# A fused image and text embedding kernel: the last affine map and the transpose of the text rows are made per batch inside the fusion turns

## The chip, the cores and the metric

One core of a Trainium2 chip runs the whole program. The metric is the device time of one execution in microseconds (us), less is better; of several runs the median is given.

## What is computed

For each of 64 batches an image is cut into 196 patches and projected to 192 numbers a patch, and 77 text tokens go through a two-layer encoder; the class token, the patches and the text rows make a sequence of 274 rows. On it follow a causal linear attention with a gate and a mixture of 16 experts. The end of the text encoder is what is at stake here: each layer ends in a batch normalization, whose statistics run over all batches and positions, so that the last one can only be applied when the last batch is through.

```python
def batchnorm(x, gamma, beta):
    mean = jnp.mean(x, axis=(0, 1))
    var = jnp.var(x, axis=(0, 1))
    return (x - mean) * jax.lax.rsqrt(var + EPS) * gamma + beta
...
    t = batchnorm(h + o, g1, b1)
    h = batchnorm(t + (t @ Wf + bf), g2, b2)     # last of the text encoder, twice
...
h = jnp.concatenate([image_tokens, text], axis=1)  # 197 + 77 rows of 192
h = h + attention(layernorm(h))
h = h + experts(layernorm(h))
```

## The kernel before

Three phases follow one another, each a block of its own, in which every engine has one list of instructions in program order; a new block begins when all engines have ended the one before.

**text_phase** makes the image rows (written to a DRAM tensor) and the text encoder. The text lives transposed in the tile `h` (tile name t_h in the profile): the 192 features on the partitions (128 in the first half, 64 in the second), 64 x 77 positions in the free dimension. At the end of a layer a loop over 16 steps of four batches computes `t + t @ Wf + bf` with its statistics; `affine` (lines 585 to 596, VectorE and one GpSimd instruction) then turns the statistics into a scale and a shift for each feature, `aff2`. After the last layer comes a stage of its own, called the **turning stage** below: ScalarE applies `aff2` to four batches at a time into `tb` (lines 369 and 371), TensorE transposes each batch with two transposes against the identity (lines 514 and 515; one of 128 features, one of 64), and VectorE copies the result to `txt` (line 625), which holds the text rows of all 64 batches with the positions on the partitions.

**fusion_phase** begins with GpSimd memsets (lines 777 to 789), the loads of the weights and a wait of all engines for these. Then come 68 turns, written out without a loop (`turns`), as a pipeline in which one turn works on up to five batches: part a begins batch i, part b1 works on batch i-1, b2 and c on batches i-2 and i-3 (their counters in the code are one lower), d on i-4. Each engine takes the parts of a turn in an order written out by hand, in its own `turn` function:

- ScalarE: the copy of the text rows from `txt` into the sequence tile `h` (line 857, part a); four pairs of Exp and Relu that empty the PSUM banks of the queries and keys (lines 863 and 864, `qk_read`); the state copy (line 867); values, gate and others; the layer norm of batch i (line 889); the transposed rows.
- TensorE: `queries_keys`; `counts` (lines 1025 and 1028); `attend` (line 926), two groups g of two heads r, where the first matmul of each (g, r) waits for its `qk_read`; `states` (951); `values_gate` (977); `turned` on the rows for the router (lines 912 and 913, into the PSUM banks B[1] and B[2]); `keys_turned` (938); `numerators` (1010 and 1015); the router (1058); the transposes of the attention output (1065, also into B[1] and B[2]); `turned` on the layer norm; the output projection (1084).
- VectorE: statistics, feature maps and masks (1122, 1116), the normalized rows (1147, 1156), then for batch i the sum of image rows and position (1168), the wait for `text_ready` and the row statistics (1172); slots, the attention's denominators (1206), and so on.

**moe_phase** gathers the rows by expert and runs the experts.

Of the kernel before, what the change touches and what calls it, by code (L numbers as in the profile page):

```python
# [27 lines left out]
LAYERS = 2  # L28
HHALF = TH * TXT // 2
GATHERS = 4  # L30
FCOL = 4 * TXT
# [3 lines left out]
FSTEPS = BATCH // 4  # L35
# [62 lines left out]

def text_phase(nc, io, txt, ident, image_dram, sems):

    with ExitStack() as ctx:
        S = Scope(nc, ctx, "t")
        S.sem = lambda name: sems.sem(f"t_{name}")
        h = S.sb("h", [128, 2, BATCH * TXT])
        ids = S.sb("ids", [TXT, BATCH], I32)
# [30 lines left out]
        aff1 = S.sb("aff1", [128, 2, 2])  # L136
        aff2 = S.sb("aff2", [128, 2, 2])
        tb = S.sb("tb", [128, 2, 2, FCOL])
# [26 lines left out]
        t_ready, f_ready, u_made, u_ready = S.sem("t_ready"), S.sem("f_ready"), S.sem("u_made"), S.sem("u_ready")  # L165
        y_ready, y_turned, y_stored = S.sem("y_ready"), S.sem("y_turned"), S.sem("y_stored")
        dve_chain, passed_dve, passed_pool = S.sem("dve_chain"), S.sem("passed_dve"), S.sem("passed_pool")
# [117 lines left out]
        def _(act):  # L285
# [59 lines left out]
            for layer in range(LAYERS):  # L345
# [10 lines left out]
                with act.Fori(0, FSTEPS // 2) as j:  # L356
                    for par in range(2):
# [5 lines left out]
                                       scale=aff1[0:D1, 0, 1:2], bias=aff1[0:D1, 1, 1:2]).then_inc(t_ready, 1)  # L363
            act.wait_ge(aff2_ready, LAYERS + 1)
            with act.Fori(0, FSTEPS // 2) as j:
                for par in range(2):
                    q = 2 * j + par
                    act.wait_ge(y_stored, 4 * q + 4)
                    act.activation(tb[:, par, 0, :], h[:, 0, ds(q * FCOL, FCOL)], ACT.Identity,
                                   scale=aff2[:, 0, 0:1], bias=aff2[:, 1, 0:1])  # L370
                    act.activation(tb[0:D1, par, 1, :], h[0:D1, 1, ds(q * FCOL, FCOL)], ACT.Identity,
                                   scale=aff2[0:D1, 0, 1:2], bias=aff2[0:D1, 1, 1:2]).then_inc(y_ready, 1)
            for q in range(2):
# [3 lines left out]
        def _(pe):  # L377
# [115 lines left out]
            for layer in range(LAYERS):  # L493
# [6 lines left out]
                with pe.Fori(0, FSTEPS // 2) as j:  # L500
                    for par in range(2):
# [5 lines left out]
                        pe.matmul(ps_s[0:D1, 2 + par, 0:FCOL], wf[:, 1, D0:D], hi, start=False, stop=True).then_inc(f_ready, 1)  # L507
            with pe.Fori(0, FSTEPS // 2) as j:
                for par in range(2):
                    pe.wait_ge(y_ready, 2 * j + par + 1)  # L510
                    for k in range(4):
                        t = slice(k * TXT, (k + 1) * TXT)
                        pe.wait_ge(y_stored, 8 * j + 4 * par + k + 7)
                        pe.transpose(ps_s[0:TXT, k % 2, 0:D0], tb[:, par, 0, t], ident[:])
                        pe.transpose(ps_s[0:TXT, k % 2, D0:D], tb[0:D1, par, 1, t], ident[0:D1, 0:D1]).then_inc(y_turned, 1)

        @block.vector
        def _(dve):
# [10 lines left out]
            dve.sem_inc(u_made, 2)  # L529
            dve.sem_inc(y_stored, 8)  # L530
            dve.wait_ge(loaded, 16 * LOADS)
# [66 lines left out]
            for layer in range(LAYERS):  # L598
# [21 lines left out]
                affine(aff2, FSTEPS, 3, 2 * layer + 2, aff2_ready)  # L620
            with dve.Fori(0, BATCH // 2) as j:
                for par in range(2):
                    b = 2 * j + par
                    dve.wait_ge(y_turned, b + 1)
                    dve.tensor_copy(txt[:, ds(b, 1), :], ps_s[0:TXT, par, 0:D]).then_inc(y_stored, 1)

# [5 lines left out]

def fusion_phase(nc, io, out, txt, ident, image_dram, rows_dram, table_dram, run, sems):

    with ExitStack() as ctx:
        S = Scope(nc, ctx, "f")
        S.sem = lambda name: sems.sem(f"f_{name}")
        image = S.sb("image", [CH, 2, 2, D])
        posb = S.sb("pos_bias", [CH, 2, D])  # L640
        bias = S.sb("bias", [CH, 2, D])
# [60 lines left out]
        at_done = [S.sem("at_done0"), S.sem("at_done1")]  # L702
        kt_turned, kt_ready, st_done, st_ready = S.sem("kt_turned"), S.sem("kt_ready"), S.sem("st_done"), S.sem("st_ready")
        rows_out = [S.sem("rows_out0"), S.sem("rows_out1")]
        slots_out = [S.sem("slots_out0"), S.sem("slots_out1")]
# [141 lines left out]
        def _(act):  # L847
            act.wait_ge(made, MADE)

            def turn(i, p4, a, b1, b2, c, d):  # L850
                p2 = p4 % 2
                if a:

                    if not isinstance(i, int) or i >= 4:
                        act.wait_ge(l_ready, i - 3)
                        act.wait_ge(base_ready, i - 3)
                    act.activation(h[0:TXT, p4, 2, :], txt[:, ds(i, 1), :].rearrange("p b n -> p (b n)"), ACT.Copy).then_inc(text_ready, 1)
                if b1:
                    q = 1 - p2
                    for n in range(4):  # L860
                        act.wait_ge(qk_done, 4 * (i - 1) + n + 1)
                        act.wait_ge(fm, 4 * (i - 1) + n + 1)
                        act.activation(e_sb[:, n, :], B[3 + n][:, 0:SEQ], ACT.Exp)  # L863
                        act.activation(r_sb[:, n, :], B[3 + n][:, 0:SEQ], ACT.Relu).then_inc(qk_read, 1)
                if b2:
                    act.wait_ge(st_done, i - 1)
                    act.activation(st[:], B[0][:, 0:4 * (AD + 1)].rearrange("p (g n e) -> p g n e", g=2, n=2), ACT.Copy).then_inc(st_ready, 1)
# [36 lines left out]
        def _(pe):  # L904
# [127 lines left out]
            def turn(i, p4, a, b1, b2, c, d):  # L1032
# [4 lines left out]
                if d:  # L1037
                    counts(i - 4)
                if b2:
                    if c and not b1:  # L1040
                        pe.wait_ge(h2_ready, i - 2)
                    attend(i - 2, p2, projected=b1)
                    states(i - 2, p2)
                if b1:
                    values_gate(i - 1, q2, attended=b2)
                if c:
                    pe.wait_ge(normed, i - 2)
                    turned(rt[:, q2, :, :], B[1], B[2]).then_inc(nT_turned, 1)
                if b1:
# [3 lines left out]
                if c:  # L1053
# [6 lines left out]
                    mm.then_inc(lg_done, 1)  # L1060
                if b2:
                    pe.wait_ge(o_ready, i - 1)
                    for k in range(2):
                        for n in range(NC_):
                            mm = pe.transpose(B[1 + k][:, C_OFF[n]:C_OFF[n] + C_LEN[n]],
                                              o[0:C_LEN[n], 2 * n + k, :, :].rearrange("p h e -> p (h e)"),
                                              ident[0:C_LEN[n], 0:C_LEN[n]])
                    mm.then_inc(oT_turned, 1)
# [477 lines left out]
def build(nc, io, out):  # L1546
    with ExitStack() as ctx:
# [15 lines left out]
        with ExitStack() as texts:  # L1563
            txt = Scope(nc, texts, "g").sb("txt", [TXT, BATCH, D])
            text_phase(nc, io, txt, ident, image_dram, S)
            fusion_phase(nc, io, out, txt, ident, image_dram, rows_dram, table_dram, run, S)
        moe_phase(nc, io, out, ident, rows_dram, table_dram, run, S)
# [83 lines left out]
```

## Time and profile before

| | us |
|---|---|
| median of 3 runs (lowest, highest) | 3015.7 (3015.11, 3016.75) |
| the profiled execution | 3015.01 |
| its span, first to last instruction | 3013.1 |
| text phase, turning stage included | 0 to 913.0 |
| of it the turning stage | 863.4 to 913.0 |
| start of the fusion phase (memsets, loads) | 913.3 to 926.6 |
| fusion turns and their end, then the experts | from 926.6 |

| engine | busy us | share of the span |
|---|---|---|
| TensorE (PE) | 2732.9 | 91% |
| VectorE (DVE) | 1729.8 | 57% |
| GpSimd (POOL) | 1393.5 | 46% |
| ScalarE (ACT) | 1052.8 | 35% |

The share over the whole span is a mean over stages with different limits, so the stages are to be read one by one. PEld is the weight load of TensorE, which can run beside a matmul. In a timeline a row that says x24 is a merged row of 24 instructions: its first number is the start of the first, its second the time until the last ends, and a short idle time inside is not shown as such. What stands in square brackets is the idle time of the engine before the row and what ended it. L857 is line 857.

### The profile page before, as it was taken

What the parts mean: (1) busy time and instruction counts of PE and PEld (TensorE: products, weight loads), DVE (VectorE), ACT (ScalarE), POOL (GpSimd) and SP (SyncE); (2) the same over time, 40 slices, a digit from 0 to 9 for tenths busy, and PEclk for the clock granted to TensorE, in tenths of its full rate; (3) what the DMA queues carried; (4) which work ended last, traced back from release to release, by engine and by line L of the source; (5) the groups of instructions that cost most, each with busy time, mean ns of one, the idle gap of its engine ahead of it and who ended that gap; (6) DMA issues with size and microseconds to landing.
All of it is one profiled execution on the core that took longest, in us unless ns stands there. A gap on an engine that the chain in (4) does not pass through costs nothing. (4 is left out here: it accounts for less than half of the span.)

```text
span 3013.1 us, 84969 instructions
## 1 busy us (share of the span) xinstructions
PE 2732.9 (91%) x31030; PEld 2324.9 (77%) x31031; DVE 1729.8 (57%) x4832; ACT 1052.8 (35%) x2759; POOL 1393.5 (46%) x2080
## 2 busy tenths in 40 slices
PE   8998887888796999999999999999929999999998
PEld 8997775677544777777777877777728988889888
DVE  2107886687652777777777777777742322223222
ACT  1115554555432444444444444444301111111111
POOL 4403432234302566666666666666634444444443
PEclk9999999999876999999999999999959999999999
DMA  7870000000001111111111111111145655555553
GB/s 228 263 217 1 0 0 1 2 0 0 1 0 37 33 44 43 43 44 43 41 37 43 43 44 43 43 44 44 37 161 181 197 174 175 176 182 194 177 174 107
DMA packets 148144, 249.84 MB, mean 83 GB/s; under 512 B 47151, under 2 KB 111662, under 8 KB 147624
## 3 DMA queue, kind: packets, MB, share of 16 engines
q1 hardware_dynamic: 86168, 101.61, 11.5%
q10 hardware_dynamic: 35360, 99.89, 10.5%
q0 software_dynamic: 26352, 44.60, 4.3%
q8 instruction: 192, 3.15, 0.5%
q14 instruction: 72, 0.59, 0.1%
HBM read 185.05 MB, written 65.69 MB: 83 GB/s over the span
## 5 line engine op out<-in xcount | busy, mean ns | idle before, releaser
L1345 POOL DMA_INDIRECT out<-m_ob,m_ids x153 | 158.4, 1036 | 384.2 <-DVE m_ob L1521 379.5
L1444 PE MATMUL m_y<-m_wo,m_hidT 128*128 x1836 | 324.0, 327 | 0.7 <-DVE m_ob L1521 0.7
L1444 PEld LDWEIGHTS m_y<-m_wo,m_hidT 128*128 128x128 f32 x1836 | 294.9, 191 | 1.1 <-issue 1.0
L1427 PE MATMUL m_u<-m_xa,m_wi 128*128 128x128 f32 x1836 | 239.4, 282 | 32.4 <-issue 30.9
L1509 DVE TENSOR_SCALAR m_hidT<-m_u 128x384 f32<-128x384 f32 x153 | 85.4, 558 | 318.9 <-PE m_u L1433 318.9
L1427 PEld LDWEIGHTS m_u<-m_xa,m_wi 128*128 128x128 f32 x1836 | 232.9, 198 | 34.7 <-issue 34.7
L1379 ACT ACTIVATE m_hidT<-m_u 128x384 f32<-128x384 f32 x153 | 75.0, 490 | 515.5 <-PE m_u L1433 515.5
L829 POOL DMA_INDIRECT expert_table<-f_tid_i,f_slot x192 | 193.5, 1008 | 58.6 <-issue 53.4
L838 POOL TENSOR_SCALAR f_ob<-f_rt 99x192 f32<-99x192 f32 x192 | 155.2, 818 | 92.0 <-DVE f_rt L1235 91.9
L977 PE MATMUL f_quad<-f_wv,f_xT 128*99 128x256 f32 (+1 forms) x768 | 196.8, 391 | 0.0
L560 DVE TENSOR_REDUCE t_top<-t_scores 77x12 f32<-77x924 f32 x128 | 138.8, 1085 | 95.0 <-PE t_scores L432 95.0
L1337 POOL DMA_INDIRECT m_rows<-token_rows,m_ids x153 | 155.0, 1013 | 77.6 <-issue 50.4
L815 POOL TENSOR_TENSOR f_rs<-f_ve,f_minus_half 99x3 f32<-99x3 f32 x64 | 55.1, 861 | 280.8 <-DVE f_ve L1180 280.8
L1521 DVE SCALAR_TENSOR_TENSOR m_ob<-m_y,m_rows 128x192 f32<-128x192 f32 x153 | 64.0, 418 | 197.2 <-PE m_y L1444 197.2
L863 ACT ACTIVATE f_e<-f_quad 128x274 f32<-128x274 f32 x256 | 103.2, 403 | 197.8 <-PE f_quad L968 197.8
L569 DVE RECIPROCAL t_inv<-t_k_bank 128x77 f32<-128x77 f32 (+1 forms) x128 | 112.5, 879 | 87.5 <-PE t_k_bank L451 87.0
L1015 PE MATMUL f_quad<-f_va,f_at 128*99 128x65 f32 x1536 | 150.0, 255 | 0.0
L977 PE MATMUL f_quad<-f_wg,f_xT 128*99 128x192 f32 (+1 forms) x768 | 146.6, 331 | 0.0
L1433 PE MATMUL m_u<-m_xr,m_wi 64*128 64x128 f32 x1836 | 146.1, 293 | 0.0
L562 DVE TENSOR_TENSOR t_lowered<-t_scores,t_top 77x924 f32<-77x924 f32 x128 | 142.9, 1116 | 4.4
L1015 PEld LDWEIGHTS f_quad<-f_va,f_at 128*99 128x99 f32 x1536 | 141.1, 169 | 4.4
L977 PEld LDWEIGHTS f_quad<-f_wv,f_xT 128*99 128x99 f32 (+1 forms) x768 | 116.0, 164 | 36.3 <-issue 16.5
(246 smaller groups left out, 6822.7 us busy)
## 6 DMA issues: line engine op xcount, KB each, us to landing
m_wi<-in_wi ACTq DMA_DIRECT2D x153, 576.0 KB
t_patches<-in_patches SPq DMA_DIRECT2D x49, 768.0 KB, 5.4
token_rows<-f_rt SPq DMA_DIRECT2D x64, 150.0 KB
token_rows<-f_rt SPq DMA_DIRECT2D x64, 148.5 KB
image_rows<-t_image ACTq DMA_DIRECT2D x49, 192.0 KB, 5.5
f_image<-image_rows SPq DMA_DIRECT2D x128, 73.5 KB
m_wo<-in_wo SPq DMA_DIRECT2D x1, 9216.0 KB, 25.8
token_rows<-f_rt SPq DMA_DIRECT2D x64, 116.7 KB
```

The costliest lines, as they stand in the source:

```text
L560: dve.tensor_reduce(out=top[:, par, :, :], in_=s, axis=AX.X, op=ALU.max).then_inc(topped, 1)
L562: dve.tensor_tensor(lowered[:, par, :, :, :], s, top[:, par, :, :].unsqueeze(3).to_broadcast(wide), ALU.subtract).then_inc(lower_done, 1)
L569: dve.reciprocal(inv[:, par:1 + 2 * par, :], d_ps[:, par:1 + 2 * par, :]).then_inc(inverted, 1)
L829: pool.indirect_dma_start(out=table_dram, out_offset=bass.IndirectOffsetOnAxis(ap=slot[rows, p2, n:n + 1], axis=0), in_=tid_i[rows, p2, n: ...
L838: mm = pool.tensor_scalar(ob[:, q, n, :], rt[:, q, n, 0:D], rt[:, q, n, 2 * D:2 * D + 1], None, ALU.mult)
L977: return pe.matmul(B[3 + bank][0:CH, col:col + width], xT[rows, p2, level, C_OFF[cc]:C_OFF[cc] + CH], w[rows, level, :], start=start, stop ...
L1015: mm = pe.matmul(to(n, g, r), at[:, 2 * g + r, C_OFF[n]:C_OFF[n] + CH], va[:, p2, n, 2 * g + r, :], start=False, stop=True, skip_group_che ...
L1337: pool.indirect_dma_start(out=g[:, p, :], out_offset=None, in_=rows_dram, in_offset=bass.IndirectOffsetOnAxis(ap=idt[:, p:p + 1], axis=0), ...
L1345: pool.indirect_dma_start(out=out.rearrange("b t n -> (b t) n"), out_offset=bass.IndirectOffsetOnAxis(ap=idt[:, p:p + 1], axis=0), in_=ob[ ...
L1427: pe.matmul(ps_u[f // HC][:, c * TILE:(c + 1) * TILE], wi[:, w, f * 128:(f + 1) * 128], xa[:], start=(c == 0), stop=False, skip_group_chec ...
L1433: mm = pe.matmul(ps_u[half][:, c * TILE:(c + 1) * TILE], wi[rows, w, F + c * 128:F + (c + 1) * 128], xr[rows, :], start=False, stop=(c == ...
L1444: mm = pe.matmul(ps_y[:, 0:D], hidT[:, par, f, :], wo[:, ds(e, 1), f, :].rearrange("p e n -> p (e n)"), start=(f == 0), stop=(f == FC - 1))
```

## The change

The turning stage goes away, with its semaphores: text_phase ends when `aff2` is written. The transposed text tile `h` is now made by the caller under the name `txt` and stays resident (128 partitions, 2 x 4928 numbers) in place of the turned rows; `aff2` is handed on as `txt_aff`. In the fusion turns, for each of the 64 batches, ScalarE maps the batch's 77 columns into a small tile `tx` at the start of its turn (two instructions with a scale and a bias per partition, the second on 64 partitions), TensorE makes the two transposes between `counts` and `attend` into the first 77 partitions of bank B[1], and ScalarE copies them into the sequence tile after its four pairs of Exp and Relu, where before it copied from `txt` at the start of the turn. TensorE waits for that copy (`text_ready`) before the bank is written again.

```diff
 text_phase, ScalarE, TensorE, VectorE: the stage is taken out
-            act.wait_ge(aff2_ready, LAYERS + 1)
-            with act.Fori(0, FSTEPS // 2) as j:
-                for par in range(2):
-                    q = 2 * j + par
-                    act.wait_ge(y_stored, 4 * q + 4)
-                    act.activation(tb[:, par, 0, :], h[:, 0, ds(q * FCOL, FCOL)], ACT.Identity, ...
-                    act.activation(tb[0:D1, par, 1, :], h[0:D1, 1, ds(q * FCOL, FCOL)], ACT.Identity, ...
...
-                        pe.transpose(ps_s[0:TXT, k % 2, 0:D0], tb[:, par, 0, t], ident[:])
-                        pe.transpose(ps_s[0:TXT, k % 2, D0:D], tb[0:D1, par, 1, t], ident[0:D1, 0:D1]).then_inc(y_turned, 1)
...
-                    dve.tensor_copy(txt[:, ds(b, 1), :], ps_s[0:TXT, par, 0:D]).then_inc(y_stored, 1)
+            dve.wait_ge(aff2_ready, LAYERS + 1)
 fusion_phase, ScalarE
                 if a:
-
-                    if not isinstance(i, int) or i >= 4:
-                        act.wait_ge(l_ready, i - 3)
-                        act.wait_ge(base_ready, i - 3)
-                    act.activation(h[0:TXT, p4, 2, :], txt[:, ds(i, 1), :]..., ACT.Copy).then_inc(text_ready, 1)
+                    if i >= 1:
+                        act.wait_ge(tx_turned, i)
+                    act.activation(tx[:, 0, :], txt[:, 0, i * TXT:(i + 1) * TXT], ACT.Identity, scale=txt_aff[:, 0, 0:1], bias=txt_aff[:, 1, 0:1])
+                    act.activation(tx[0:D1, 1, :], txt[0:D1, 1, i * TXT:(i + 1) * TXT], ACT.Identity,
+                                   scale=txt_aff[0:D1, 0, 1:2], bias=txt_aff[0:D1, 1, 1:2]).then_inc(tx_made, 1)
                 if b1:
...
+                if a:
+                    act.wait_ge(tx_turned, i + 1)
+                    if i >= 4:
+                        act.wait_ge(l_ready, i - 3)
+                        act.wait_ge(base_ready, i - 3)
+                    act.activation(h[0:TXT, p4, 2, :], B[1][0:TXT, 0:D], ACT.Copy).then_inc(text_ready, 1)
 fusion_phase, TensorE
                 if d:
                     counts(i - 4)
+                if a:
+                    pe.wait_ge(tx_made, i + 1)
+                    pe.transpose(B[1][0:TXT, 0:D0], tx[:, 0, :], ident[:])
+                    pe.transpose(B[1][0:TXT, D0:D], tx[0:D1, 1, :], ident[0:D1, 0:D1]).then_inc(tx_turned, 1)
                 if b2:
...
                 if c:
                     pe.wait_ge(normed, i - 2)
+                    if a:
+                        pe.wait_ge(text_ready, i + 1)
                     turned(rt[:, q2, :, :], B[1], B[2]).then_inc(nT_turned, 1)
...
                 if b2:
+                    if a and not c:
+                        pe.wait_ge(text_ready, i + 1)
                     pe.wait_ge(o_ready, i - 1)
```

## Rows read from the trace of the kernel before

**Rows 1.** Busy us by stage: length, PE, PEld, DVE, ACT, POOL, granted clock, DMA, GB/s.

```profile
863.60:913.20 49.60, 47.53 (x128) 25.96 (x128) 22.64 (x64) 18.72 (x32) 0.00 (x0) 0.50 0.00 0
913.20:926.60 13.40, 0.00 (x0) 0.00 (x0) 0.00 (x0) 0.01 (x1) 13.23 (x18) 0.50 0.44 131
1300.00:1319.20 19.20, 18.63 (x184) 15.28 (x183) 15.01 (x53) 8.38 (x25) 12.24 (x17) 1.00 0.16 43
```

**Rows 2.** Timeline around the turning stage: start us, us, engine, line, idle before.

```profile
863.25 0.16 DVE L596 TENSOR_TENSOR t_aff<-t_vecs,t_shift 128x2 f32<-128x2 f32 x1
...
912.68 0.35 DVE L625 COPY g_txt<-t_scores 77x192 f32 x1 [0.39 <-PE t_scores L515]
...
913.32 0.53 POOL L777 MEMSET f_pad_ids<- 128x513 int32 x1 [50.50 <-POOLq L101]
...
926.59 0.36 ACT L857 ACTIVATE f_h<-g_txt 77x192 f32<-77x192 f32 x1 [18.18 <-POOL f_tid L789]
...
930.60 0.56 DVE L1168 TENSOR_TENSOR f_h<-f_image,f_pos_bias 99x384 f32<-99x384 f32 x1 [2.78 <-DMA f_image<-image_rows]
```

**Rows 3.** Timeline of TensorE inside the turning stage, one batch and the next.

```profile
905.05 0.49 PE L514 MATMUL t_scores<-g_ident,t_tb 128*77 128x128 f32 x1
905.48 0.39 PE L515 MATMUL t_scores<-g_ident,t_tb 64*77 64x64 f32 x1
905.79 0.49 PE L514 MATMUL t_scores<-g_ident,t_tb 128*77 128x128 f32 x1
```

**Rows 4.** Timeline of TensorE in one fusion turn.

```profile
1522.13 0.29 PE L1028 MATMUL f_bank<-f_hot,f_ones 99*99 99x16 bf16 x3
...
1528.68 0.30 PE L912 MATMUL f_bank<-g_ident,f_rt 99*128 99x99 f32 x1
...
1529.21 0.62 PE L938 MATMUL f_bank<-g_ident,f_qk 128*99 128x128 f32 x4
1529.76 0.92 PE L1010 MATMUL f_quad<-f_st,f_qk 64*99 64x65 f32 x16
```

**Rows 5.** Timeline inside attend, narrow windows; the last row is a late turn's.

```profile
1522.93 0.35 PE L926 MATMUL f_quad<-f_qk 64*99 64x99 f32 x2
...
1523.24 0.33 PE L926 MATMUL f_quad<-f_qk 64*99 64x99 f32 x2
...
1522.34 1.50 PEld L926 LDWEIGHTS f_quad<-f_qk 64*99 64x99 f32 x24
...
2178.69 1.13 PEld L926 LDWEIGHTS f_quad<-f_qk 64*99 64x99 f32 x24 [1.40 <-DVE f_h L1244]
```

**Rows 6.** Timeline of ScalarE in the same turn.

```profile
1517.27 0.35 ACT L857 ACTIVATE f_h<-g_txt 77x192 f32<-77x192 f32 x1
1520.14 0.40 ACT L863 ACTIVATE f_e<-f_quad 128x274 f32<-128x274 f32 x1 [2.52 <-PE f_quad L968]
...
1522.77 0.42 ACT L864 ACTIVATE f_r<-f_quad 128x274 f32<-128x274 f32 x1
1524.88 0.39 ACT L867 ACTIVATE f_st<-f_bank 128x260 f32<-128x260 f32 x1 [1.69 <-PE f_bank L951]
```

**Rows 7.** Timeline of VectorE in the same turn.

```profile
1523.24 1.59 DVE L1116 TENSOR_TENSOR f_at<-f_quad,f_mask 99x548 f32<-99x548 f32 x2 [0.16 <-PE f_quad L926]
...
1528.24 0.88 DVE L1172 BATCH_NORM_STATS2 f_st<-f_h 99x6 f32<-99x192 f32 x3
...
1532.96 0.17 DVE L1206 TENSOR_SCALAR f_den<-f_quad 99x12 f32<-99x12 f32 x1 [1.88 <-PE f_quad L1015]
```

**Rows 8.** Groups by line: operation, shapes, count, busy us, mean ns of one, idle before.

```profile
L889 ACT ACTIVATE f_ln<-f_h,f_nb,f_rs 99x192 f32<-99x192 f32 x192 | 91.2, 538 | 36.3 <-POOL f_nb L819 36.3
...
L319 ACT ACTIVATE t_v<-t_q_bank 77x192 f32<-77x192 f32 x128 | 34.7, 321 | 66.3 <-PE t_q_bank L419 66.2
...
L360 ACT ACTIVATE t_tb<-t_h,t_aff 128x308 f32 x32 | 20.6, 642 | 57.1 <-DVE t_h L612 44.4 <-DVE t_aff L596 12.7
```

**Rows 9.** Busy us by stretch at the start of the fusion turns, as rows 1.

```profile
936.00:944.00 8.00, 7.02 (x20) 4.14 (x22) 1.34 (x3) 2.42 (x7) 0.00 (x0) 0.50 0.00 0
952.00:957.00 5.00, 4.07 (x14) 2.15 (x12) 0.44 (x1) 1.17 (x4) 0.00 (x0) 0.50 0.00 0
```

More of the change, by code:

```diff
@@ L96, in sem, with text_phase @@
         return self.ctx.enter_context(self.nc.semaphore(f"{self.prefix}_{name}"))
-def text_phase(nc, io, txt, ident, image_dram, sems):
+def text_phase(nc, io, h, aff2, ident, image_dram, sems):
     with ExitStack() as ctx:
@@ L103, in text_phase @@
         S.sem = lambda name: sems.sem(f"t_{name}")
-        h = S.sb("h", [128, 2, BATCH * TXT])
         ids = S.sb("ids", [TXT, BATCH], I32)
@@ L136, in text_phase @@
         aff1 = S.sb("aff1", [128, 2, 2])
-        aff2 = S.sb("aff2", [128, 2, 2])
         tb = S.sb("tb", [128, 2, 2, FCOL])
@@ L165, in text_phase @@
         t_ready, f_ready, u_made, u_ready = S.sem("t_ready"), S.sem("f_ready"), S.sem("u_made"), S.sem("u_ready")
-        y_ready, y_turned, y_stored = S.sem("y_ready"), S.sem("y_turned"), S.sem("y_stored")
         dve_chain, passed_dve, passed_pool = S.sem("dve_chain"), S.sem("passed_dve"), S.sem("passed_pool")
@@ L363, in _ @@
                                        scale=aff1[0:D1, 0, 1:2], bias=aff1[0:D1, 1, 1:2]).then_inc(t_ready, 1)
-            act.wait_ge(aff2_ready, LAYERS + 1)
-            with act.Fori(0, FSTEPS // 2) as j:
-                for par in range(2):
-                    q = 2 * j + par
-                    act.wait_ge(y_stored, 4 * q + 4)
[L369 to L372, printed above, removed]
             for q in range(2):
@@ L507, in _ @@
                         pe.matmul(ps_s[0:D1, 2 + par, 0:FCOL], wf[:, 1, D0:D], hi, start=False, stop=True).then_inc(f_ready, 1)
[L508 to L513, printed above, removed]
-                        pe.transpose(ps_s[0:TXT, k % 2, 0:D0], tb[:, par, 0, t], ident[:])
-                        pe.transpose(ps_s[0:TXT, k % 2, D0:D], tb[0:D1, par, 1, t], ident[0:D1, 0:D1]).then_inc(y_turned, 1)
         @block.vector
@@ L529, in _ @@
             dve.sem_inc(u_made, 2)
-            dve.sem_inc(y_stored, 8)
             dve.wait_ge(loaded, 16 * LOADS)
@@ L620, in _, with fusion_phase @@
                 affine(aff2, FSTEPS, 3, 2 * layer + 2, aff2_ready)
[L621 to L624, printed above, removed]
-                    dve.tensor_copy(txt[:, ds(b, 1), :], ps_s[0:TXT, par, 0:D]).then_inc(y_stored, 1)
+            dve.wait_ge(aff2_ready, LAYERS + 1)
 def carry(engine, sem):
     engine.sem_inc(sem, 1)
-def fusion_phase(nc, io, out, txt, ident, image_dram, rows_dram, table_dram, run, sems):
+def fusion_phase(nc, io, out, txt, txt_aff, ident, image_dram, rows_dram, table_dram, run, sems):
     with ExitStack() as ctx:
@@ L639, in fusion_phase @@
         image = S.sb("image", [CH, 2, 2, D])
+        tx = S.sb("tx", [128, 2, TXT])
         posb = S.sb("pos_bias", [CH, 2, D])
@@ L703, in fusion_phase @@
         kt_turned, kt_ready, st_done, st_ready = S.sem("kt_turned"), S.sem("kt_ready"), S.sem("st_done"), S.sem("st_ready")
+        tx_made, tx_turned = S.sem("tx_made"), S.sem("tx_turned")
         rows_out = [S.sem("rows_out0"), S.sem("rows_out1")]
@@ L852, in turn @@
                 if a:
-                    if not isinstance(i, int) or i >= 4:
-                        act.wait_ge(l_ready, i - 3)
-                        act.wait_ge(base_ready, i - 3)
-                    act.activation(h[0:TXT, p4, 2, :], txt[:, ds(i, 1), :].rearrange("p b n -> p (b n)"), ACT.Copy).then_inc(text_ready, 1)
+                    if i >= 1:
[3 more added lines that the diff above has]
+                                   scale=txt_aff[0:D1, 0, 1:2], bias=txt_aff[0:D1, 1, 1:2]).then_inc(tx_made, 1)
                 if b1:
@@ L1563, in build @@
         with ExitStack() as texts:
-            txt = Scope(nc, texts, "g").sb("txt", [TXT, BATCH, D])
-            text_phase(nc, io, txt, ident, image_dram, S)
-            fusion_phase(nc, io, out, txt, ident, image_dram, rows_dram, table_dram, run, S)
+            txt = Scope(nc, texts, "g").sb("txt", [128, 2, BATCH * TXT])
+            txt_aff = Scope(nc, texts, "g").sb("txt_aff", [128, 2, 2])
+            text_phase(nc, io, txt, txt_aff, ident, image_dram, S)
+            fusion_phase(nc, io, out, txt, txt_aff, ident, image_dram, rows_dram, table_dram, run, S)
         moe_phase(nc, io, out, ident, rows_dram, table_dram, run, S)
```

## The prediction

> **What bounds the kernel now.** The views were read in this order: the busy times by stage, the timeline around the stage that goes, then one fusion turn engine by engine, and last, in very narrow windows, the place of that turn where the new work is put. The stages are laid end to end, each in a block of its own, so a stage's length counts in full unless something else ran in its shadow. In the turning stage TensorE is busy 47.53 of 49.60 us at half the granted clock, VectorE and ScalarE less than half of it, GpSimd not at all, and no DMA moves anything [rows 1]: it hides nothing of another stage. A fusion turn is a TensorE turn: 18.63 of 19.20 us busy at full clock, while ScalarE has 8.38 and VectorE 15.01 [rows 1]. So the reader is to see two things: the stage that goes is pure path, and what is added to TensorE in a turn is on the path too, unless TensorE is waiting near that place. Whether it is, the merged rows do not say; rows 5 do.
>
> **What goes.** The scale and shift are written at 863.25 + 0.16 = 863.41; the last copy of the turning stage ends at 912.68 + 0.35 = 913.03, and GpSimd's first memset of the fusion phase starts 0.29 later, after 50.5 us of idling at the block's end [rows 2]. Nothing in the fusion phase's start needs the turned rows: it is memsets and loads of weights, bound by 13.23 us of GpSimd work [rows 1]. The whole of it, SP's loads and the image loads queued behind them included, moves forward by 913.03 - 863.41 = **49.6 us**. The program's code after that is the same up to the turns.
>
> **What is added on ScalarE.** Two maps per batch in place of one copy at the same place, and one copy from PSUM later. A map has scale and bias from columns of a tile; such instructions take 538 ns for 192 columns and 642 ns for 308 [rows 8], about 0.9 ns a column, so some 0.43 us for 77 columns and 0.86 for the two, where 0.35 stood. They begin at about 1517.3 and end by 1518.2; the next instruction, the first Exp, starts at 1520.14 after 2.52 us of waiting for TensorE [rows 6]. Cost nothing; without that wait it would be 0.5 a turn. The copy from PSUM (0.32 for the same shape [rows 8]) stands after the last Relu, which ends at 1523.19, and before the state copy, which now waits 1.69 us for TensorE [rows 6]: nothing again. Queued behind the new wait for the transposes is that state copy, and TensorE's numerators wait for it; the transposes end near 1522.6, before the last Relu, so the wait is over when it is reached.
>
> **Who gets the text later.** `text_ready` came at 1517.6 and will come at about 1523.6. VectorE needs it before the row statistics at 1528.24 [rows 7]; TensorE before the router transposes at 1528.68 [rows 4]. Both have more than 4.5 us left. The copy's waits for older batches were satisfied a turn before at the old place and are easier at the new one. In turn 0 the chain is map, transposes, copy from 926.59 on: 0.86 + 0.74 + 0.32, with semaphores some 2.2 us, so 928.8; VectorE's sum of the image starts only at 930.60, held by the image DMA [rows 2]. Nothing.
>
> **What is added on TensorE.** Two transposes per batch between `counts` and `attend`. The trace of before has the very instructions only at half clock: the pair has a pitch of 905.79 - 905.05 = 0.74 us there, 0.43 for the first and 0.31 for the second [rows 3]; halved, 0.37, the upper end. At full clock the nearest rows are four transposes of 128 columns, 0.55 from the first start to the next line's start [rows 4], some 0.11 to 0.14 each; half as many columns give 0.06, so 0.17 to 0.20. What lies between these ends: at half clock a transpose like the four would have a pitch of some 0.28, and the stage's first has 0.43. The stage alternates between 128 and 64 active rows, twice a pair, and I put the 0.15 down to that. In the turn that change comes once already, between `counts` (99 rows) and `attend` (64), and the pair only moves it between its own two transposes. I take 0.21 us, nearer the lower end, and keep 0.16 to 0.37. It can't be below nothing: TensorE is never idle before `attend` in a full turn.
>
> **What hides it.** Inside `attend` the second group begins at 1522.93 with head r = 0 (two passes by 1523.03), but its partner r = 1, which in the first group starts beside r = 0, starts at 1523.24 [rows 5]. It waits for its `qk_read`, the last Relu, 1522.77 + 0.42 = 1523.19 [rows 6]: 0.05 before. In the late turn, where no Relu is awaited, the same 24 weight loads take 1.13 us where the full turn takes 1.50 [rows 5]. So TensorE waits some **0.31 us** in each full turn for ScalarE's chain of four pairs, which hangs on `queries_keys`, ahead of the new transposes. The same gap of 0.21 between these two starts stands in all 61 full turns, the `attend` of 999.4 to that of 2161.4 us; one of them is shown. Transposes put before `attend` move its first group, not its end: 0.21 of 0.31 are used, and the turn stays as long as it is. With 0.37 the rest is 0.06 x 61 = 3.7 us. If this cover were gone, the pair would cost 64 x 0.21 = 13.4 us. What does move is the first mask on VectorE, which waits 0.16 for that first group [rows 7]: VectorE runs some 0.2 later until the denominators, where it waits 1.88 us for TensorE [rows 7]. In the first two or three turns the clock is low in part [rows 9] and the pair costs up to 0.74; there is no `attend` yet in turn 1, and in turns 2 and 3 its wait is longer. I put 0.5 us for turn 1.
>
> **The sum.** Against the profiled execution: 3015.0 - 49.6 + 0 x 64 + 0.5 = **2965.9 us**, say 2966. The median of the runs is 0.7 above that execution, less than any term left open.
>
> **The rivals.** (1) **The pair is on the path.** If the wait inside `attend` moves with the pair (for instance because the Relu chain is delayed by the new instructions on ScalarE) or the pair is dearer than 0.31, each turn grows: 64 x 0.21 to 64 x 0.37, so 13.4 to 23.7 us, 2979 to 2990. Against it: the maps sit in 2.52 us of idle time. For it: the cover is only 0.31 us, the pair's price at full clock is not in the trace.
>
> (2) **The start of the turns loses the clock.** TensorE idles longer before the turns, and the clock's steps in the first turns may fall elsewhere. The stretches 936 to 944 and 952 to 957 ran at 0.50 [rows 9], the stretches between and after them to 972 mostly at full. If some 21 us of full-clock work there ran at half, it would cost 21 us: 2987. If the two slow stretches ran at full, it would give back (8 + 5) / 2 = 6.5: 2959.
>
> (3) **Slower: the new transposes take the clock down in every turn.** The turning stage, in which TensorE did nothing but transposes, ran at 0.50 from end to end although it was busy 47.53 of 49.60 us [rows 1]; a full turn ran at 1.00. If the pair, beside the small matmuls of `counts`, made the clock fall in each turn, the work after it would take double. It decides from 49.6 / 64 = 0.78 us of work per turn: `attend` alone (1.6 us) at half clock makes 64 x 1.6 = 102 us more, 3068. Against it: the turn has two runs of transposes of about 1 us each already, one of them 1528.68 to 1529.76 [rows 4], and the clock stays at 1.00.
> The Trainium skill, "TensorE: Matmul & The Clock Gate", Part 4: PE-mode transpose, says that transposes in PE mode do not count as activity for the clock gate. The turning stage agrees with it; by that rule alone a transpose is a hole in each turn, and the time would be this rival's.
>
> (4) **The stage's time does not go away**, because the block's end or the fusion's start is held by something else (a load, an instruction fetch): the time stays within 0.2% of 3015. The profile shows no DMA and no GpSimd work in that stage [rows 1].
>
> **How the numbers follow.** The forecast, 2960 to 2971, has 0.76; (1) 0.13; (2) on its slow side 0.05; (3) 0.03; (4) 0.03. The likeliest gives 2966. The range runs from 2960 (the start's clock luck) to 2982, which takes in the lower part of (1), a pair of up to 0.56 us with the cover kept, and leaves out less than 2 in 10. About 0.2%, 6 us, is what a measurement of this kernel can tell from no change; so faster 0.94, same 0.03, slower 0.03.
>
> **What would show it.** Right: the first memset of the fusion phase some 0.3 us after the last write of the scale and shift; the distance of one `attend` to the next unchanged at 19.37 us within 0.05; the gap inside `attend` shrunk from 0.21 to nearly nothing; the Exp still waiting for TensorE; the full turns at clock 1.00. Wrong: a turn longer by 0.2 or more with the gap gone (the pair dearer than thought) or with the gap still there (the Relu moved), a clock below 1.00 in the turns, or a pause between the blocks. That the pair itself costs less than 0.31 between `counts` and `attend` is the point on which the forecast stands.

## The result: 2925.6 us, 40 us below the forecast

| | us |
|---|---|
| before, median of the runs beside it (lowest, highest) | 3015.55 (3015.11, 3016.75) |
| after, median of 4 runs (lowest, highest) | 2925.6 (2924.98, 2927.1) |
| ratio after to before, 95% interval | 0.9702 (0.9685, 0.9719) |
| span of the profiled execution, before and after | 3013.1 and 2923.2 |
| forecast, and its range | 2966 (2960 to 2982) |

The sign was right and the time lay below the range. The two traces were laid side by side at marks that both have (starts, us):

| stretch | before | after | difference | forecast |
|---|---|---|---|---|
| start to the last write of scale and shift | 863.25 | 864.27 | +1.0 | 0 |
| that write to the fusion phase's first memset | 50.07 | 5.14 | -44.9 | -49.6 |
| that memset to the first `attend` | 45.80 | 44.04 | -1.8 | +0.5 |
| first `attend` to the 63rd of 64 | 1202.32 | 1200.65 | -1.7 | 0 |
| that `attend` to the experts' first down matmul (`m_y`) | 112.49 | 112.48 | 0.0 | 0 |
| first to last down matmul of the experts | 730.80 | 688.22 | **-42.6** | 0 |
| the rest | 8.4 | 8.4 | 0.0 | 0 |
| sum | | | -90 | -49.1 |

So nearly half of the gain comes from a phase that the change does not touch, some 1360 us behind the stage that went, and the stage that went gave back 5 us less than its length. The +1.0 of the first row is no effect: in the runs below that write starts anywhere from 862.1 to 865.7.

**The block's end.** Timeline of after (start us, us, engine, line, operation, idle before), which answers to [rows 2]:

```profile
863.16 0.69 POOL L279 TENSOR_TENSOR t_rstd<-t_var_eps,t_minus_half 128x2 f32<-128x2 f32 x1 [48.14 <-DVE t_var_eps L568]
...
864.27 0.16 DVE L574 TENSOR_TENSOR g_txt_aff<-t_vecs,t_shift 128x2 f32<-128x2 f32 x1
...
869.41 0.53 POOL L753 MEMSET f_pad_ids<- 128x513 int32 x1 [5.56 <-POOLq L101]
```

The memset does not follow the write by 0.3 us, as forecast, but by 5. It names GpSimd's own sequencer (POOLq) as releaser. For line 101, the block's end, the two traces have these rows (durations in ns, then the start), before first and after second; the other engines' entries of after stand below it:

```profile
L101 POOLq DRAIN  x1: 6043/6043/6043, 862.1 to 862.1; - x1
```

```profile
L101 ACTq DRAIN  x1: 734/734/734, 856.3 to 856.3; - x1
L101 PEldq DRAIN  x1: 2243/2243/2243, 857.4 to 857.4; - x1
L101 POOLq DRAIN  x1: 6043/6043/6043, 863.1 to 863.1; - x1
L101 DVEq DRAIN  x1: 17/17/17, 864.7 to 864.7; - x1
```

DRAIN is the instruction with which each engine's list of a block ends in these traces. GpSimd's last work in the text phase is the `pow` for the last root. The drain stands in the profile from the start of that `pow` (0.04 us ahead of it) for 6.04 us and ends 5.32 us behind the `pow`'s end, in both kernels, and the new block waits for it. In before it ended at 868.1, early in the turning stage and unseen; after, nothing covers it. The end of the fusion phase has another, of 6.43 us in both kernels (before 2224.7 to 2231.1, with no other engine busy), which the change leaves as it is.

**The turn.** TensorE around the pair, ScalarE in the same turn, and the costs by line (count, busy us, mean ns), which answer to [rows 4 to 8]:

```profile
1513.52 0.29 PE L1010 MATMUL f_bank<-f_hot,f_ones 99*99 99x16 bf16 x3
1513.66 0.31 PE L1023 MATMUL f_bank<-g_ident,f_tx 128*77 128x128 f32 x1
1513.91 0.28 PE L1024 MATMUL f_bank<-g_ident,f_tx 64*77 64x64 f32 x1
1513.92 1.47 PE L908 MATMUL f_quad<-f_qk 64*99 64x99 f32 x24
1515.31 0.92 PE L933 MATMUL f_bank<-f_va,f_kt 99*64 99x65 f32 x24
...
1508.67 0.44 ACT L831 ACTIVATE f_tx<-g_txt,g_txt_aff 128x77 f32<-128x77 f32 x1
1509.01 0.44 ACT L832 ACTIVATE f_tx<-g_txt,g_txt_aff 64x77 f32<-64x77 f32 x1
1511.53 0.40 ACT L839 ACTIVATE f_e<-f_quad 128x274 f32<-128x274 f32 x1 [2.09 <-PE f_quad L950]
...
1514.17 0.42 ACT L840 ACTIVATE f_r<-f_quad 128x274 f32<-128x274 f32 x1
1514.44 0.34 ACT L846 ACTIVATE f_h<-f_bank 77x192 f32<-77x192 f32 x1
1516.28 0.39 ACT L849 ACTIVATE f_st<-f_bank 128x260 f32<-128x260 f32 x1 [1.50 <-PE f_bank L933]
...
L831 ACT ACTIVATE f_tx<-g_txt,g_txt_aff 128x77 f32<-128x77 f32 x64 | 28.0, 438 | 25.7 <-POOL f_tid L765 25.6
L846 ACT ACTIVATE f_h<-f_bank 77x192 f32<-77x192 f32 x64 | 21.5, 336 | 1.0 <-PE f_bank L1024 1.0
```

From the last start of `counts` to the first of `attend` the median of 50 full turns went from 0.122 to 0.301 us, and the second head of `attend`, whose passes ran 0.007 us behind those of the first, now runs 0.059 behind them: 0.18 and 0.05 more, so the pair costs 0.23 us. From the last start of `counts` to the first of `states` it is 1.698 us in both kernels: all of it is hidden. The turn is 19.367 us in both. The two maps end long before the Exp, which still waits 2.09 us for TensorE; the copy follows the last Relu, and the state copy still waits 1.50.

**Clock and stages.** Busy us by stretch (length; PE, PEld, DVE, ACT, POOL; granted clock, DMA share, GB/s) of after, which answer to [rows 1, 9]: the block's end, the way to the first `attend`, a turn, and one iteration of the experts' loop. Below, before from its memset to its first `attend`.

```profile
864.40:869.40 5.00, 0.00 (x0) 0.00 (x0) 0.03 (x1) 0.00 (x0) 0.00 (x0) 0.50 0.00 0
869.40:914.00 44.60, 18.87 (x89) 11.76 (x90) 8.38 (x29) 13.69 (x38) 15.72 (x24) 0.65 0.20 59
1300.00:1319.20 19.20, 18.63 (x187) 15.47 (x185) 14.75 (x53) 9.17 (x26) 12.26 (x17) 1.00 0.16 43
2385.20:2466.60 81.40, 81.40 (x686) 77.05 (x685) 25.98 (x73) 13.71 (x37) 36.91 (x36) 1.00 0.58 190
```

```profile
913.30:959.10 45.80, 18.98 (x72) 11.81 (x74) 8.39 (x29) 11.15 (x30) 15.72 (x24) 0.59 0.20 57
```

Five microseconds in which every engine stands still are what an uncovered drain looks like. The full turn is at clock 1.00, as before.

**The experts.** The waits of TensorE in that phase of before, two stretches of its timeline on both sides of a pause, and the stretches by clock:

```profile
PE m_u L1427 <- issue: 30.9, 6, 5.3
...
2432.40 2.12 PE L1444 MATMUL m_y<-m_wo,m_hidT 128*128 x12
...
2439.87 2.90 PE L1427 MATMUL m_u<-m_xa,m_wi 128*128 128x128 f32 x12 [5.35 <-issue]
...
2439.80:2443.20 3.40, 3.33 (x20) 3.14 (x22) 0.00 (x0) 0.00 (x0) 0.00 (x0) 0.55 0.03 5
2443.20:2521.00 77.80, 77.80 (x659) 73.59 (x656) 24.90 (x69) 13.34 (x35) 33.83 (x33) 1.00 0.59 188
```

In the experts' phase of after the same view has one row:

```profile
PE m_y L1434 <- DVE m_ob L1511: 0.7, 1, 0.7
```

Before has six pauses of 5.0 to 5.35 us in which TensorE waits for nothing that the profile shows, one at each jump back of the experts' loop (an iteration of before takes 88.4 to 88.8 us from branch to branch, of after 81.5). They are 30.9 us. Around the end of each the granted clock is at 0.50 (1.2 GHz) for 3.4 or 6.8 us, partly within the pause, and the matmuls behind it run at that level. Some 22 us at 0.50 lie behind the six pauses; half of that, 11, is nearly all of the other 11.7 of the 42.6, so I put these down to it. That the pauses have to do with the fetching of instructions is read from the page's list of DMA queues (packets, MB, share), before first:

```profile
q8 instruction: 192, 3.15, 0.5%
```

```profile
q8 instruction: 139, 2.28, 0.4%
```

### The profile page after: what moved, and what is told of

It reads as the page before. It is cut to its first block and busy times, and to the rows that moved or that the text cites. A ratio compares the mean times of both kernels' runs of the same rounds, so it can differ in the third digit from the quotient of the medians.

```text
span 2923.2 us, 84708 instructions
## 1 busy us (share of the span) xinstructions
PE 2669.7 (91%) x31030; PEld 2286.9 (78%) x31031; DVE 1701.1 (58%) x4768; ACT 1074.1 (37%) x2855; POOL 1394.8 (48%) x2080
## 5 line engine op out<-in xcount | busy, mean ns | idle before, releaser
L1417 PE MATMUL m_u<-m_xa,m_wi 128*128 128x128 f32 x1836 | 231.1, 276 | 1.6 <-ACT m_xa L1373 1.6
L1417 PEld LDWEIGHTS m_u<-m_xa,m_wi 128*128 128x128 f32 x1836 | 225.9, 193 | 2.2 <-issue 2.2
```

Source lines behind the costliest of these rows:

```text
L1417: pe.matmul(ps_u[f // HC][:, c * TILE:(c + 1) * TILE], wi[:, w, f * 128:(f + 1) * 128], xa[:], start=(c == 0), stop=False, skip_group_chec ...
```

## The experiments

Theory A: the pauses hang on where the loop starts in the list, and the change removed them by moving it. Rival B: they hang on the work (the stage, the rows' placement). For the turn: theory C, the wait inside `attend` hides the pair; rival D, the pair is not what matters there. For the block's end: theory E, GpSimd's drain holds the memset; rival F, the drain takes its time whenever the others are done.

The place of the loop is moved with semaphore increments on TensorE that nobody waits for, ahead of the loop. They are not free, and their cost is told apart from the pauses by the experts' own length.

**32 increments, kernel before.**

```diff
+            for _ in range(32):
+                pe.sem_inc(padded, 1)
```

> The kernel before with 32 semaphore increments ahead of TensorE's loop of the experts and nothing else. Theory (place of the code): TensorE's instructions are fetched in blocks of 256 (16 KB), the loop of 1615 instructions touches 8 of them where it began before and 7 where it begins after the change, 16 instructions further modulo 256; 32 further it touches 7 too, so the six pauses of 5.1 us vanish with their low clock: 3015 - 42.6 = about 2973 us. Rival (the gain in the experts came with the data layout or the missing stage): 3015 us, the pauses stay.

2971.8 us (ratio 0.9853, 0.9834 to 0.9873). The experts take 688.23 us, with no pause. The turning stage and all data are as before, so B falls: 32 idle instructions are worth 43 us.

**112 and 240 increments, kernel after** (the same edit with other numbers).

> The changed kernel with 112 semaphore increments ahead of the same loop. Theory (place of the code): the loop begins 112 instructions further in its block, still 7 blocks: 2925 to 2927 us, no pauses. Rival (any shift breaks a lucky place): up to 2968 us.

2938.76 us (0.9744, 0.9724 to 0.9763); experts 688.22, no pause.

> The changed kernel with 240 semaphore increments ahead of the same loop, which puts it at the same place modulo 256 as in the kernel before. Theory (place of the code): 8 blocks, the six pauses come back: 2925.6 + 42.6 = about 2968 us. Rival (data layout or missing stage): 2926 us, no pauses. Rival (the increments themselves cost): 2926 + 12 = 2938 us without pauses.

2958.39 us (0.9809, 0.9789 to 0.9829); experts 688.22, no pause. What both take more than after (13 and 33 us) is mostly the increments themselves, which the first expectation had left out: from the 63rd `attend` to the experts' first down matmul it is 10.6 and 30.6 us longer. Another 3.3 are the clock at the start of the turns (next section). The second was meant to bring the pauses back, by the place of the loop's start in a block of 256 (its number modulo 256, **place** below): 203, as in before. It didn't, so either the rule was wrong or the count was off by a few.

**200 increments, kernel after.**

> The changed kernel with 200 semaphore increments on TensorE ahead of the experts' loop (they cost about 0.14 us each, 25 to 28 us). Theory, the six pauses hang on where the loop of 1615 instructions starts within a fetched block of 256 instructions: of the places tried so far, 203 (before) pauses, 235 and 219, 75, 203 (240 more, counted to within a few instructions), 39 do not; if the count is off by a few instructions, the loop touches one block more for starts in the 79 places below the boundary, and 163 lies in the middle of them: six pauses of about 5.1 us, experts 730 us instead of 688.2, time about 2994 to 2998. Rival, not the place within a block but something else (the place in a larger buffer, the length of the code ahead): no pauses, experts 688.2, time about 2951 to 2955.

2977.33 us, one run. The pauses are back in a kernel without the turning stage, shorter than before's. Waits of TensorE in the experts' phase, and the page's queue row:

```profile
PE m_u L1420 <- issue: 13.0, 6, 2.3
PE m_u L1426 <- issue: 1.6, 3, 0.5
...
q8 instruction: 193, 3.16, 0.5%
```

Experts 711.2 us, in place of the expected 730: six pauses of 2.0 to 2.3 us and not of 5.1, and three short ones behind them, with the clock at 0.50 behind three only. Pauses and clock (10 us at 0.50) make some 20 of the 23 us more; the other 3 stay open. The 193 packets are again 54 more than the 139 of the run with 140 increments below. So the place in a block does decide, and the count has to be off by at least one between the two kernels.

**8 increments, kernel before.**

> The kernel before with 8 semaphore increments on TensorE ahead of the experts' loop. 200 increments in the changed kernel (place 163) brought six pauses of 2.0 to 2.3 us; before (203) has 5.0 to 5.35; 235 and the later 203, which by that must lie just across a boundary, have none. Theory, the loop start of before lies within a few instructions below the end of a fetched block, so that both that block and the next are missing at the jump back: 8 more instructions carry it across, no pauses, experts 688.2 us, 2969 to 2973 us. Rival, the boundary lies between 8 and 32 instructions on: the pauses stay, experts 730 us, about 3016.

2973.02 us (0.9860, 0.9843 to 0.9878); experts 688.22, no pause; TensorE's waits there and the queue row:

```profile
PE m_u L1430 <- ACT m_xa L1384: 1.1, 1, 1.1
PE m_y L1447 <- DVE m_ob L1524: 0.7, 1, 0.7
...
q8 instruction: 138, 2.26, 0.4%
```

Eight instructions that do nothing take 43 us off the kernel before. By the rule, its loop starts at most 8 instructions short of a boundary. The increments themselves cost nothing here, nor did the 32: from the 63rd `attend` to the first down matmul it is 112.2 and 112.4 us, as in before.

**140 and 168 increments, kernel after**, for the other end of the bad places.

> The changed kernel with 140 semaphore increments ahead of the experts' loop, place 103. The loop's 1615 instructions are six blocks of 256 and 79 more, so that starts in the last 79 places below the boundary at about 204 touch one block more: places from about 125 on. Theory: 103 lies outside, no pauses, experts 688.2 us, about 2945 us. Rival, the stretch of bad places is wider than 79 (a place up to the next one tried without pauses, 75): six pauses, experts over 705 us, 2960 or more.

2944.25 us, one run; experts 688.22, no pause, as expected.

> The changed kernel with 168 semaphore increments, place 131, just inside the stretch of 79 places that the theory counts from about 125 to 203. Theory: six pauses of about 2 us or less, experts 700 to 712 us, about 2960 to 2975 us. Rival, the stretch is narrower and does not come from the loop's length: no pauses, experts 688.2, about 2949.

2953.45 us, one run; experts 693.6, one pause of 3.8 us, at the first jump back, and one iteration fetched anew (148 packets, 9 more). This is neither of the two expectations. TensorE's waits there:

```profile
PE m_u L1420 <- issue: 3.8, 1, 3.8
```

All places together, with the run that each comes from (the number of increments; in the run without the pair, next, the list is shorter):

| place | 39 (no pair) | 75 (after + 112) | 103 (after + 140) | 131 (after + 168) | 163 (after + 200) | 203 (before) | 203 (after + 240) | 211 (before + 8) | 219 (after) | 235 (before + 32) |
|---|---|---|---|---|---|---|---|---|---|---|
| pauses | 0 | 0 | 0 | 1 of 3.8 | 6 of 2.2 | 6 of 5.1 | 0 | 0 | 0 | 0 |

The bad places begin between 103 and 163 and end between 203 and 211. 1615 is six blocks and 79 instructions, so a loop that starts in the last 78 places ahead of a boundary touches one block more than otherwise; a stretch of that length that ends near 204 fits all places but the half-bad 131, which would lie just inside it. That the room for fetched blocks is too small for that one block more is argued from this, not shown, and so is the reason why the pause is longest close to the boundary (there the first block and the next one are both needed at once).

**No pair from batch 4 on, kernel after**; the text rows of those batches are not transposed.

```diff
                     pe.wait_ge(tx_made, i + 1)
-                    pe.transpose(B[1][0:TXT, 0:D0], tx[:, 0, :], ident[:])
-                    pe.transpose(B[1][0:TXT, D0:D], tx[0:D1, 1, :], ident[0:D1, 0:D1]).then_inc(tx_turned, 1)
+                    if i < 4:
+                        pe.transpose(B[1][0:TXT, 0:D0], tx[:, 0, :], ident[:])
+                        pe.transpose(B[1][0:TXT, D0:D], tx[0:D1, 1, :], ident[0:D1, 0:D1]).then_inc(tx_turned, 1)
+                    else:
+                        pe.sem_inc(tx_turned, 1)
```

> The changed kernel without the two transposes in batches 4 to 63 (a semaphore increment in their place; the text columns of these batches are left over from older work, so the output is not the reference's). Theory (the pair lies in TensorE's wait for the last Relu): the turn stays at 19.37 us, the gap inside attend is back to 0.21, total 2925 to 2927 us. Rival (the pair is on the path and something else paid it back): 60 x 0.24 = 14 us less, 2911 us.

2927.76 us (0.9712, 0.9695 to 0.9728). The turn is 19.367 and the gap inside `attend` is back at 0.212: 60 pairs taken away give nothing (the time is 2 us longer, at the start of the turns: next section). The pair is fully hidden.

**The pair twice.**

```diff
                     pe.transpose(B[1][0:TXT, 0:D0], tx[:, 0, :], ident[:])
+                    pe.transpose(B[1][0:TXT, D0:D], tx[0:D1, 1, :], ident[0:D1, 0:D1])
+                    pe.transpose(B[1][0:TXT, 0:D0], tx[:, 0, :], ident[:])
                     pe.transpose(B[1][0:TXT, D0:D], tx[0:D1, 1, :], ident[0:D1, 0:D1]).then_inc(tx_turned, 1)
```

> The changed kernel with the pair of transposes done twice in every batch (the second time the same again). If the wait inside `attend` hides the pair and about 0.03 us of that cover is left (gap 0.026 after, 0.212 before), a second pair of some 0.24 us is not hidden: the turn grows from 19.367 by 0.2 to 0.3 us, the gap stays near zero, and the run takes 61 x 0.2 to 0.3 = 12 to 18 us more than the changed kernel, 2938 to 2944 us. Rival, there is other slack behind `attend` that takes it up: the turn stays at 19.37 and the time at 2925 to 2929. Rival, transposes weigh on the clock: a granted clock under 1.00 in full turns and over 2960 us.

2947.73 us (0.9772, 0.9756 to 0.9788), 22 us more than after, somewhat above the expectation. The turn is 19.700. TensorE around the two pairs:

```profile
1508.12 0.29 PE L1010 MATMUL f_bank<-f_hot,f_ones 99*99 99x16 bf16 x3
1508.26 0.31 PE L1023 MATMUL f_bank<-g_ident,f_tx 128*77 128x128 f32 x1
1508.50 0.28 PE L1024 MATMUL f_bank<-g_ident,f_tx 64*77 64x64 f32 x1
1508.71 0.33 PE L1025 MATMUL f_bank<-g_ident,f_tx 128*77 128x128 f32 x1
1508.97 0.28 PE L1026 MATMUL f_bank<-g_ident,f_tx 64*77 64x64 f32 x1
1508.98 1.33 PE L908 MATMUL f_quad<-f_qk 64*99 64x99 f32 x24
```

The second pair moves the first start of `attend` by 0.472 us and the turn by 0.333; `attend` gets shorter by the 0.139 between. So 0.14 us of cover was left, not 0.03: the gap between two starts of `attend` had shown only part of the wait. With the 0.23 of the first pair the cover is 0.37. (Some 2 of the 22 us are again the start of the turns.)

**The pair behind `attend`** in place of ahead of it.

```diff
+                if b2:
+                    if c and not b1:
+                        pe.wait_ge(h2_ready, i - 2)
+                    attend(i - 2, p2, projected=b1)
                 if a:
                     pe.wait_ge(tx_made, i + 1)
                     pe.transpose(B[1][0:TXT, 0:D0], tx[:, 0, :], ident[:])
                     pe.transpose(B[1][0:TXT, D0:D], tx[0:D1, 1, :], ident[0:D1, 0:D1]).then_inc(tx_turned, 1)
                 if b2:
-                    if c and not b1:
-                        pe.wait_ge(h2_ready, i - 2)
-                    attend(i - 2, p2, projected=b1)
```

> The changed kernel with the pair moved behind `attend`, ahead of `states`. There the wait for the last Relu is already over, so nothing covers the pair: the gap inside `attend` goes back to 0.21 us, the turn grows by the pair's whole price, 0.24 to 0.4 us (the active rows change once more often), and the run takes 15 to 25 us more than the changed kernel, 2940 to 2951. Rival, the place is indifferent because TensorE has slack later in the turn: turn 19.37, time 2925 to 2929.

2957.62 us (0.9804, 0.9788 to 0.9820), 32 us more than after; turn 19.842, gap 0.213. The pair lies bare, and costs 0.475 a turn, more than the expected 0.24 to 0.4: from L1027 to L1028 0.265 and from there to `states` 0.208. 61 turns make 29 of the 32 us. The same two instructions cost 0.23 between `counts` and `attend`, and 0.47 behind `attend` or behind another pair.

**The last root by ScalarE and VectorE**, in place of GpSimd's `pow`, with a Sqrt of a dummy ahead.

```diff
-                for k in range(2):
+                for k in range(2 if layer < LAYERS - 1 else 1):
...
+            act.activation(warm[:], one_cols[:, 0, 0:2], ACT.Sqrt)
+            act.wait_ge(var_ready, 2 * LAYERS)
+            act.activation(rstd[:], var_eps[:], ACT.Sqrt).then_inc(rstd_ready, 1)
...
+                if n == 2 * LAYERS:
+                    ch.step(dve.reciprocal(rstd[:], rstd[:]))
+                    ch.settle()
```

> The changed kernel with the last reciprocal root of the text phase taken by ScalarE (Sqrt) and VectorE (reciprocal) in place of GpSimd's pow, so that GpSimd has nothing to do in the last microseconds of that phase. If GpSimd's drain of 6.04 us at the block's end is what holds the fusion phase's first memset until 5.0 us behind the last write of the scale and shift, it now starts some 8 us or more earlier and is hidden: the memset follows the affine by about 0.3 us, and the time falls by 4 to 5 us, to 2920.5 to 2922 us, less what the new chain of root and reciprocal costs against pow (between -0.5 and +1.5 us). Rival, the drain takes its 6 us whenever the other engines are done: the memset stays 5 us behind and the time stays at 2925 to 2928.

2922.14 us (2921.1 to 2922.49; 0.9689, 0.9673 to 0.9705), 3.5 less than after and the best of all. The block's end in its trace, and its timeline:

```profile
L101 POOLq DRAIN  x1: 6063/6063/6063, 814.4 to 814.4; - x1
...
864.14 0.16 DVE L581 TENSOR_TENSOR g_txt_aff<-t_vecs,t_shift 128x2 f32<-128x2 f32 x1
864.79 0.53 POOL L760 MEMSET f_pad_ids<- 128x513 int32 x1 [49.60 <-POOLq L101]
```

The drain starts 49 us earlier and is over long before; the memset follows the last write by 0.65 us in place of 5.14. F falls, E holds. Of the 4.5 us gained there, 2.3 are lost by the 63rd `attend`, to the clock at the start of the turns (next section) and some come back behind it.

## Why the prediction was right and wrong

**What goes: the step "it hides nothing of another stage" failed.** The busy rows had zero for GpSimd in the turning stage [rows 1], and I read that as standing still. A drain does not count as busy; 4.5 to 5 of the 49.6 us covered it. The row that could have said so was in before's trace, at 862.1, on the line that the memset's releaser names, L101 [rows 2]; once the root was taken off GpSimd, the memset followed the write by 0.65 us. The Trainium skill, "VectorE: DVE Perf Modes", The DRAIN you can't avoid, gives about 12 ns, constant on all engines, for the drains of the preamble and the postamble. That does not carry over to the drains at a block's end inside the program, which these are: VectorE's is 211 ns before and 17 after, TensorE's 748 and 2243, GpSimd's 6043 in both.

**The sum lacked a term: the experts, -42.6. This is the step that put the time outside the range.** The prediction says that the code is the same up to the turns; for all behind the turns the sum has nothing and gives no reason. The code there is the same too, but not its place. The pauses stood in before's trace with "issue" as their only reason, and no row of that phase stood behind the sum. With them taken out on both sides the change is worth 2925.6 against 2973.0 (8 increments) or 2971.8 (32), 46 to 47 us, close to the 49 of the sum, but 3.4 of it are the luck of the next paragraph: the 44.9 from the block's end are what the change itself is shown to be worth. The 42.6 belong to where the list happened to fall.

**The start of the turns: rival (2), on its fast side, 3.4 us.** Before had 0.50 from 862.5 to 944.4, 951.2 to 958.0 and 971.7 to 975.1; after had it only until 897.6 and from 907.9 to 911.3. But the runs with 112, 200 and 240 increments, which have the same code of the turns, took 45.7 to 45.9 us from memset to first `attend` and 1202.1 to 1202.3 from there to the 63rd, as before did. So this is not the change's doing but falls one way or the other; what tips it stays open.

**On TensorE: right that the pair is hidden, with three sizes off.** The pair at 0.21 measured 0.23 where it stands. The cover of 0.31 measured 0.37, and the prediction's own rows had that: 1.50 us of weight loads in the full turn less 1.13 in the late one [rows 5]. The upper end of the price, 0.37, was the half-clock pitch of 0.74 halved; uncovered, the pair took 0.47 at clock 1.00, well over half. That the price depends on the neighbours, which I had put down to changes of active rows, agrees with 0.23 behind matmuls of 99 rows and ahead of 64, where the pair adds no change of rows (99 and 128 taken as one: the first transpose starts 0.05 behind the last of `counts`, as these do among themselves), against 0.47 behind 64 rows, where it adds two; that the row change is the cause was not tested alone. **On ScalarE: right.** 0.43 for a map measured 0.438, 0.32 for the copy 0.336, and all of it lies in waits. Rival (1) fell with the unchanged turn; what it would have cost, the pair behind `attend` shows: 29 us in 61 turns, above the 13.4 to 23.7 that I had given it.

**Rival (3) fell.** The full turn with the pair stands at clock 1.00, the one with two pairs as well. The Trainium skill, "TensorE: Matmul & The Clock Gate", Part 4: PE-mode transpose, which says that transposes do not count as activity, agrees with the turning stage at 0.50 [rows 1]; two or four transposes more in a turn of other matmuls did not lower the clock here. **Rival (4)** held for 4.5 to 5 of 49.6 us, by a way that I had not named.

## What to carry to other kernels

Before costing an edit, look for pauses of an engine put down to "issue" at the jumps of a loop anywhere in the program, and compare the instruction queue's packets with the length of the list: an edit elsewhere moves that loop, and a handful of idle instructions tells whether a gain is the edit's or the place's. A stage in which an engine shows no work can still hide that engine's drain at the block's end, so read the block-end line of every engine before taking a stage for pure path. And an insertion is cheapest where its neighbours make the same change anyway and a wait follows: the same two transposes cost 0 ahead of a wait, and 0.47 us behind it.

## What the runs showed of the chip

- A loop of 1615 TensorE instructions runs without a fetch or is fetched again in every iteration, 9 blocks of 16 KB at a time, according to its place alone; each jump back then costs a pause of 2.0 to 5.35 us and often some microseconds at the lower clock, 42.6 us in all in before.
- GpSimd's drain at the end of the text phase takes 6.04 to 6.06 us, whether other engines work or not; it begins with its last instruction of the block and ends 5.32 us behind that one's end. At the end of the fusion phase it takes 6.43 us, at the end of the experts 1.86.
- Semaphore increments that nobody waits for are not free on TensorE: ahead of the experts' loop 112 took 10.6 us and 240 took 30.6, while 8 and 32 took nothing that shows.
- A pair of fp32 transposes (128 and 64 features of 77 rows) costs 0.23 or 0.47 us at clock 1.00, by what stands before and behind it, and 0.74 at 0.50 in a row of such pairs.
